# A fused decoder layer: the start of its scan stage, taken one batch at a time

## The chip, the core and the metric

One NeuronCore of a Trainium2 chip runs the whole kernel. The metric is the device time of one execution in microseconds; of the kernel before there are three runs and one profiled execution. The engines are TensorE (PE, matmuls, with weight loads as PEld), VectorE (DVE), ScalarE (ACT), GpSimd (POOL) and SyncE (SP), which here only issues DMAs. Each works through its own instructions in program order and waits on semaphores.

## What is computed

A decoder layer in three parts, each followed by x = layernorm(x + part(x)), for 2 batches of 256 tokens with 512 channels. The first part, a selective scan, is the one that the change touches:

```python
A = -jnp.exp(A_log)                                   # 512 x 16
xp = jnp.einsum('bld,rd->blr', x, x_proj_w)           # 16 + 16 + 16 columns
dt_in, B, C = xp[..., :16], xp[..., 16:32], xp[..., 32:]
dt = jax.nn.softplus(jnp.einsum('blr,dr->bld', dt_in, dt_proj_w) + dt_proj_b)
dA = jnp.exp(dt[..., None] * A)
dBx = dt[..., None] * B[:, :, None, :] * x[..., None]
h = dA_t * h + dBx_t                                  # over the 256 tokens
y = jnp.einsum('bdn,bn->bd', h, C_t)                  # + D * x
```

The second part is attention of 32 query heads over 8 key and value heads, whose keys and values come from a context of 2 x 512 tokens and from x itself; q and k are RMS-normed. The third part is a choice of 2 out of 8 experts, each a 512x512 matmul with a ReLU.

## The kernel before

Every engine's program is written out by hand, with its semaphores. float32 operands of the large matmuls are split into two float16 halves (hi and lo), and a product is the sum of three matmuls.

**The scan stage** works on channels in partitions and tokens along the free dimension. A step j (0 to 7) is one batch and 128 channels; each step has four quarters c of four states, so there are 32 quarters Q. For a quarter, ScalarE writes dA into PSUM (`exps`: one small Copy, four Exp), GpSimd writes dBx (`dBx`, a product of B, broadcast to all partitions, with u = dt*x), VectorE scans (`scan`) and multiplies by C in the same function; GpSimd then adds pairs (`pair_add`) and TensorE sums over states into y. Beside it, keys and values of the context are computed: TensorE's `ctx_block`, ScalarE's `k_square` and `k_high`, GpSimd's `rk_of` (with a `pow`), VectorE's `k_low`.

**The weights and the context** for those come in six groups of four tiles of 128x512 float32 (`pieces`, 1 MB each). Each tile is split into hi and lo: group 0 by VectorE (tiles 0 and 1: a cast and a subtraction each) and GpSimd (tiles 2 and 3: a conversion and a subtraction each); of groups 1 to 5 ScalarE makes the four highs (`split_high`), VectorE the lows of tiles 0 and 1 (of groups 1 to 4 from copies that TensorE's `bring` puts into PSUM) and GpSimd those of tiles 2 and 3.

**The preamble.** SyncE loads x transposed, 512 columns (both batches) in four DMAs by channels, then group 0. ScalarE issues the load of wx and eight small ones on its queue. TensorE projects both batches at once (L1107, 48x512), ScalarE copies the result to `xp_s`; SyncE writes B and C of both batches to a scratch in HBM and reads them back broadcast, in chunks of four states (`b_chunk`, `c_chunk`, 512 KB each, into `Bb` and `Cb`). TensorE makes dt before the softplus, of both batches, once all eight small loads are there (L1113). The softplus of a batch is made of max(v, 0) and of log1p(exp(-|v|)) with a correction: ScalarE does four Abs (`sp_abs`), then Exp, Ln, Exp over 1024 columns (`sp_logs`); VectorE does `sp_positive`, `sp_error`, `sp_correct`, and the sum `sp_sum`, which is the semaphore `dt_ready`. Batch 0's arrays lie in SBUF (`sp_e[0]`, `sp_l[0]`, `sp_r[0]`, `sp_u[0]`); of batch 1, `sp_e[1]` is the PSUM tensor POG. Both softpluses, except for batch 1's sum, stand ahead of the first scan. ScalarE's Relu at L641 make batch 1's max.

GpSimd's order around there is: its two splits of group 0, u(0), dBx(0,0), dBx(0,1), the lows of group 1, dBx(0,2), those of group 2, dBx(0,3), u(1), dBx(1,0), those of group 3, `pair_add(0, 0)`, those of group 4, three dBx, and so on. Tile names in the trace: RB and RA are the two large areas of SBUF, kTc and Vc_hi, Vc_lo the places of the context's keys and values, which at first hold arriving groups and softplus arrays; SR and POG are PSUM.

Of the kernel before, what the change touches and what calls it, by code (L numbers as in the profile page):

```python
# [7 lines left out]
ALU = mybir.AluOpType  # L8
# [43 lines left out]
def decoder_layer(nc, xT, pieces, wx, wdt, dtb, alog, dskip, qnw, knw, wa, wb,  # L52
                  wg, bg, be, scratch, out):
    ctx = ExitStack()
    with ctx:
# [125 lines left out]
        def ring(n):  # L181
# [29 lines left out]
        x_ld = [sem(f"x_ld{c}") for c in range(HC)]  # L211
# [5 lines left out]
        N_SMALL = 8  # L217
# [3 lines left out]
        def _(sp):  # L221
            for c in range(HC):
                sp.dma_start(xT_s[:, c, :], xT[c * P:(c + 1) * P, :]).then_inc(x_ld[c], 16)
# [27 lines left out]
            c_chunk(0, 3)  # L251
            group(4)
            group(5)

            def turn_k(j, blk):

                sp.wait_ge(S["k_lo"], 2 * j + blk + 1)
                if j == 0 and blk == 0:
                    sp.wait_ge(S["split_v"], 8)
                    sp.wait_ge(S["split_p"], 8)  # L260
# [80 lines left out]
        def _(pool):  # L341
# [174 lines left out]
        def _(act):  # L516
            act.dma_start(wx_s, wx.rearrange("(c p) r -> p c r", p=P)).then_inc(S["ld_wx"], 16)
            small = [(wdt_s[0:DTR, :], wdt), (dtb_s[:, :], dtb),
                     (A_s[:, :], alog), (dsk_s[:, :], dskip), (qkw[:, :], qnw), (knw_s[:, :], knw),
                     (wg_s[:, :, :], wg.rearrange("(c p) e -> p c e", p=P)), (bg_s[:, :], bg.partition_broadcast(P))]  # L520
            assert len(small) == N_SMALL
            for dst, src in small:
                act.dma_start(dst, src).then_inc(S["ld_small"], 16)
            act.preload_act_table_set("natural_log_exp_and_others")
            act.wait_ge(S["xp_mm"], 1)
            act.activation(xp_s[0:48, :], PS[1][0:48, 512:1024], ACT.Copy).then_inc(S["xp_sb"], 1)
            act.wait_ge(S["ld_small"], 16 * N_SMALL)
# [21 lines left out]
            act.wait_ge(S["zc_ready"], 1)  # L549

# [61 lines left out]
            def ctx_kv(Q):  # L612
# [866 lines left out]
```

## Time and profile before

| | us |
|---|---|
| median of 3 runs | 817.36 |
| lowest and highest | 814.48, 819.73 |
| the profiled execution, whole | 816.66 |
| its span on the core | 814.8 |
| PE busy | 734.9 (90%) |
| DVE busy | 604.4 (74%) |
| ACT busy | 474.3 (58%) |
| POOL busy | 395.8 (49%) |

The scan stage ends at about 173 us, keys and values of x follow until about 242 us, then attention and the experts, in which TensorE is the busiest. The change touches instructions of the first 65 us only. Times in the rows count from the start of the span; "idle before" is time in which the engine had nothing to run, with what ended it.

### The profile page before, as it was taken

The numbers are of one execution on the slowest core, as the hardware profiler recorded it, in microseconds if no ns is written. First come the engines' busy times: TensorE is split into PE (matmuls) and PEld (weight loads), VectorE is DVE, ScalarE is ACT, GpSimd is POOL, SyncE is SP. The second block draws the span as 40 slices with busy tenths as digits, with TensorE's granted clock in tenths as the row PEclk, the third lists the DMA queues.
The fourth block names the chain that finished last, engine by engine and source line by source line (L and its number), as shares of the span: only waits on it lengthen the run. The fifth ranks groups of instructions, "written<-read, shape, count | busy, mean of one in ns | idle before, by whom it ended". The sixth has DMA issues, their size and how long they took to land.

```text
span 814.8 us, 15408 instructions
## 1 busy us (share of the span) xinstructions
PE 734.9 (90%) x5448; PEld 452.3 (56%) x5448; DVE 604.4 (74%) x997; ACT 474.3 (58%) x1054; POOL 395.8 (49%) x347
## 2 busy tenths in 40 slices
PE   4578888889998999999999799999999998989995
PEld 2144444554455666766766566766666666544442
DVE  4987999984338877876976766976876868457665
ACT  4857686764547775774765664764756757223221
POOL 2799999944114334333531522531551444048881
PEclk8599999999999999999999899999999999999998
DMA  7702642116256896886885966984975987711311
GB/s 262 317 1 52 156 88 43 26 27 155 31 161 140 143 188 125 142 167 119 172 153 99 171 127 120 169 151 97 196 160 85 184 161 143 161 53 54 101 52 51
DMA packets 246457, 101.91 MB, mean 125 GB/s; under 512 B 230048, under 2 KB 230112, under 8 KB 245488
## 3 DMA queue, kind: packets, MB, share of 16 engines
q1 hardware_dynamic: 244432, 100.76, 58.1%
q8 instruction: 45, 0.74, 0.4%
q10 hardware_dynamic: 1952, 0.19, 0.2%
q14 instruction: 28, 0.23, 0.1%
HBM read 43.18 MB, written 1.11 MB: 54 GB/s over the span
## 4 chain that ended last, share of the span: by engine, by line
PE 46%; DVE 27%; issue 11%; POOL 7%; ACT 7%; DMA 2%; ACTq 1%; DVEq 0%; POOLq 0%
PE SR L1415 9%; PE POG L1273 9%; PE POG L1312 6%; DVE mx L976 6%; DVE SR L863 5%; PE POG L1249 5%; PE SR L1288 4%; PE SR L1123 3%; PE POG L1123 3%; POOL RB L399 3%; PE SR L1291 2%; PE POG L1259 2%; DVE RA L956 2%; DVE RB L956 2%; DVE RA L945 2%
## 5 line engine op out<-in xcount | busy, mean ns | idle before, releaser
L715 ACT ACTIVATE RB<-SR,negb,cq 128x768 f32<-128x768 f32 x128 | 126.9, 991 | 135.5 <-DVE negb L983 134.0
L477 POOL TENSOR_TENSOR cq<-ssq,half 128x4 f32<-128x4 f32 x32 | 32.4, 1014 | 270.2 <-DVE ssq L950 270.2
L418 POOL TENSOR_TENSOR RB<-RB 128x512 f16<-128x512 f32 x96 | 128.8, 1342 | 8.0
L976 DVE TENSOR_REDUCE mx<-SR 128x1 f32<-128x768 f32 x128 | 121.5, 949 | 6.1 <-PE SR L1291 6.1
L1288 PE MATMUL SR<-kTc,RA 128*128 (+1 forms) x384 | 105.7, 385 | 5.2 <-issue 4.2
L1312 PE MATMUL POG<-RA,RB 128*128 128x128 f16 x768 | 106.9, 221 | 0.0
L1312 PE MATMUL POG<-RA,Vc_hi 128*128 128x128 f16 x1024 | 94.0, 221 | 3.2 <-DVE RA L961 2.8
L1415 PE MATMUL SR<-RB 128*128 128x512 f16 x384 | 85.2, 384 | 2.8 <-DVE RB L890 1.7
L416 POOL TENSOR_SCALAR RB<-RB 128x512 f16<-128x512 f32 x96 | 76.2, 794 | 23.8 <-PE SR L1415 15.7
L1312 PEld LDWEIGHTS POG<-RA,Vc_hi 128*128 (+1 forms) x1024 | 74.5, 101 | 19.1 <-issue 3.8
L1249 PE MATMUL POG<-RB 128*128 128x512 f16 x360 | 82.6, 379 | 1.9 <-POOL RB L418 1.5
L956 DVE SCALAR_TENSOR_TENSOR RB<-RB,rl 128x768 f16<-128x768 f32 x64 | 81.9, 1280 | 0.7 <-ACT RB L699 0.7
L1273 PE MATMUL POG<-RB,RA 128*128 128x512 f16 x336 | 77.1, 379 | 0.0
L399 POOL TENSOR_TENSOR RB<-RB,Vc_lo 128x1024 f32<-128x1024 f32 x32 | 74.9, 2353 | 0.6
L863 DVE TENSOR_TENSOR_SCAN SR<-SR,RB 128x1024 f32<-128x1024 f32 x32 | 73.2, 2288 | 1.4 <-POOL RB L399 0.8
L956 DVE SCALAR_TENSOR_TENSOR RA<-RB,rl,RA 128x768 f16<-128x768 f32 x64 | 69.6, 1088 | 0.6 <-ACT RA L699 0.6
L945 DVE SCALAR_TENSOR_TENSOR RA<-POG,qkw,RA 128x512 f16<-128x512 f32 x30 | 22.5, 751 | 58.3 <-ACT RA L691 58.3
L1415 PEld LDWEIGHTS SR<-RB 128*128 128x128 f16 x384 | 37.7, 99 | 49.2 <-issue 5.7
L1291 PE MATMUL SR<-RB,RA 128*128 (+1 forms) x384 | 64.1, 276 | 0.2 <-issue 0.2
L1312 PEld LDWEIGHTS POG<-RA,RB 128*128 (+1 forms) x768 | 60.0, 99 | 0.1
L699 ACT ACTIVATE RA<-RB,rl 128x768 f16<-128x768 f32 x64 | 59.1, 924 | 0.0
L699 ACT ACTIVATE RB<-RB,rl 128x768 f16<-128x768 f32 x64 | 59.0, 923 | 0.0
(148 smaller groups left out, 1282.8 us busy)
## 6 DMA issues: line engine op xcount, KB each, us to landing
RB<-wa SPq DMA_DIRECT2D x48, 256.0 KB, 4.2
RB<-wb SPq DMA_DIRECT2D x48, 256.0 KB, 4.0
RB<-scratch SPq DMA_DIRECT2D x16, 512.0 KB, 5.2
kTc<-pieces SPq DMA_DIRECT2D x4, 1024.0 KB, 8.6
RA<-be SPq DMA_DIRECT2D x1, 2048.0 KB, 7.8
RB<-xT SPq DMA_DIRECT2D x4, 256.0 KB, 3.8
Vc_hi<-pieces SPq DMA_DIRECT2D x1, 1024.0 KB, 17.7
RB<-pieces SPq DMA_DIRECT2D x1, 1024.0 KB, 19.6
```

The lines of the kernel that those rows point to most:

```text
L399: pool.tensor_tensor(Wset[j % 2][c].rearrange("p (n t) -> p n t", n=NPC), Bb[:, c * NPC:(c + 1) * NPC, :], ub, ALU.mult).then_inc(S["dBx_r ...
L418: last = pool.tensor_tensor(w[1][:, c, :], f[:, c, :], w[0][:, c, :], ALU.subtract)
L699: act.activation(phl[r][:, 0:KL], Pb[(s - 1) % RING], ACT.Copy, scale=rl[:, k:k + 1]).then_inc(S["p_hi"], 1)
L715: act.activation(Pb[s % RING], ring(ph + s)[0], ACT.Exp, scale=cq[:, h, t:t + 1], bias=negb[:, s:s + 1], accum_out=lsum[:, s:s + 1]).then_ ...
L863: dve.tensor_tensor_scan(scn[c % 2], scn[c % 2], W[c], 0.0, ALU.mult, ALU.add).then_inc(S["h_ready"], 1)
L956: dve.scalar_tensor_tensor(phl[r][:, KL:2 * KL], Pb[r], rl[:, k:k + 1], phl[r][:, 0:KL], ALU.mult, ALU.subtract).then_inc(S["p_lo"], 1)
L976: dve.reduce_max(mx[:, s:s + 1], ring(ph + s)[0], AX.X).then_inc(S["mx_done"], 1)
L1249: last = pe.matmul(bank[:, :], wA[w][:, c, h * HD:(h + 1) * HD], xh[a][:, c, :], start=(m == 0), stop=(m == 11))
L1273: last = pe.matmul(bank[:, :], oT[a][:, h, t * P:(t + 1) * P], wB[w][:, h, :], start=(h == 0 and (a, w) == PASS[0]), stop=(h == GRP - 1 an ...
L1288: pe.matmul(at_c, q[a][:, h, t * P:(t + 1) * P], kTc[w][:, g, b * SC:(b + 1) * SC], start=(m == 0), stop=(m == 2))
L1312: last = pe.matmul(PO[:, t * P:(t + 1) * P], v, pt[r][:, a * KT + k, :], start=(m == 0), stop=(m == 3 * KT - 1))
L1415: last = pe.matmul(fbank[t], xh[a][:, c, t * P:(t + 1) * P], w[l][:, c, :], start=(m == 0), stop=(m == 11))
```

## The change

- x is loaded in three DMAs: batch 0 in two (128 x 2 x 256 each), then batch 1 in one.
- TensorE projects batch 0 alone (`xp(0)`, 256 columns), computes its dt (`dt_in(0)`), and then does the same for batch 1. For dt it waits for wdt and dtb only (`ld_dt`).
- Of the small loads wdt, dtb and alog stay on ScalarE's queue; the other five move to SyncE's, behind group 0. The write of B and C to the scratch is one DMA for each batch, batch 1's ahead of group 4; group 1 now stands behind the first three chunks and group 2 next to it.
- `sp_abs` and `sp_positive` wait for dt by pairs of channel groups instead of for all four.
- The exponential of A_log stands behind batch 0's logs on ScalarE, and A's sign behind batch 0's sum on VectorE.
- ScalarE's logs of batch 1 stand behind `exps(0, 0)`; VectorE's `sp_error(1)` and `sp_correct(1)`, and the products qkw and dsk, behind the first scan.
- All four tiles of group 0 are split by GpSimd.
- Counts that semaphores are compared with follow (`split_v` two less, `split_p` two more); some waits are added so that buffers that are used twice stay ordered.

```diff
@@ SyncE
-            for c in range(HC):
-                sp.dma_start(xT_s[:, c, :], xT[c * P:(c + 1) * P, :]).then_inc(x_ld[c], 16)
+            for k, (c0, c1, b) in enumerate(((0, 2, 0), (2, 4, 0), (0, 4, 1))):
+                sp.dma_start(xT_s[:, c0:c1, b * SX:(b + 1) * SX],
+                             xT[c0 * P:c1 * P, b * SX:(b + 1) * SX].rearrange("(c p) t -> p c t", p=P)).then_inc(x_ld[k], 16)
...
             group(0)
-            sp.wait_ge(S["xp_sb"], 1)
-            for b in range(NB):
+            small = [(dsk_s[:, :], dskip), (qkw[:, :], qnw), (knw_s[:, :], knw),
+                     (wg_s[:, :, :], wg.rearrange("(c p) e -> p c e", p=P)), (bg_s[:, :], bg.partition_broadcast(P))]
...
+            for dst, src in small:
+                sp.dma_start(dst, src).then_inc(S["ld_small"], 16)
+
+            def bc_out(b):
+                sp.wait_ge(S["xp_sb"], b + 1)
                 sp.dma_start(scratch[b], xp_s[DTR:DTR + 2 * NS, b * SX:(b + 1) * SX]).then_inc(S["bc_out"], 16)
-            group(1)
-            sp.wait_ge(S["bc_out"], 32)
+
+            bc_out(0)
+            sp.wait_ge(S["bc_out"], 16)
             b_chunk(0, 0)
             c_chunk(0, 0)
             b_chunk(0, 1)
+            group(1)
+            c_chunk(0, 1)
             group(2)
-            c_chunk(0, 1)
...
@@ GpSimd, split(g)
+                if g == 0:
+                    pool.wait_ge(pc_ld[g], 16)
+                    for k in range(GRP_LD):
+                        hi_lo(stg[g][:, k, :], pc[0][:, k, :], pc[1][:, k, :], S["split_hi_p"], k, S["split_p"])
+                    return
                 for k in (2, 3):
-                    if g == 0:
-                        pool.wait_ge(pc_ld[g], 16)
-                        hi_lo(stg[g][:, k, :], pc[0][:, k, :], pc[1][:, k, :], S["split_hi_p"], k - 2, S["split_p"])
-                        continue
@@ ScalarE
-            small = [(wdt_s[0:DTR, :], wdt), (dtb_s[:, :], dtb),
-                     (A_s[:, :], alog), (dsk_s[:, :], dskip), (qkw[:, :], qnw), (knw_s[:, :], knw),
-                     (wg_s[:, :, :], wg.rearrange("(c p) e -> p c e", p=P)), (bg_s[:, :], bg.partition_broadcast(P))]
-            assert len(small) == N_SMALL
-            for dst, src in small:
-                act.dma_start(dst, src).then_inc(S["ld_small"], 16)
+            act.dma_start(wdt_s[0:DTR, :], wdt).then_inc(S["ld_dt"], 16)
+            act.dma_start(dtb_s[:, :], dtb).then_inc(S["ld_dt"], 16)
+            act.dma_start(A_s[:, :], alog).then_inc(S["ld_alog"], 16)
...
+            xp_evac(0)
             sp_abs(0)
             sp_logs(0)
+            xp_evac(1)
+            act.wait_ge(S["ld_alog"], 16)
+            act.activation(A_s[:, :], A_s[:, :], ACT.Exp).then_inc(S["A_exp"], 1)
             sp_abs(1)
-            sp_logs(1)
...
             exps(0, 0)
+            sp_logs(1)
             for c in range(HC):
                 act.activation(dt_s[:, HC + c, :], dtp[1][c], ACT.Relu, bias=dtb_s[:, c:c + 1]).then_inc(S["sp_max"], 1)
-            act.wait_ge(S["qkw_ready"], 2)
@@ VectorE
             sp_sum(0)
-            sp_error(1)
-            sp_correct(1)
+            dve.wait_ge(S["A_exp"], 1)
+            dve.tensor_scalar(A_s[:, :], A_s[:, :], -1.0, None, ALU.mult).then_inc(S["A_ready"], 1)
...
                 scan(j, c)
                 if Q == 0:
+                    dve.wait_ge(S["ld_small"], 16 * N_SMALL)
+                    dve.tensor_tensor(qkw[:, :], qkw[:, :], knw_s[:, :], ALU.mult).then_inc(S["qkw_ready"], 1)
+                    dve.tensor_scalar(dsk_s[:, :], dsk_s[:, :], 1.0, None, ALU.add).then_inc(S["qkw_ready"], 1)
+                    sp_error(1)
+                    sp_correct(1)
                     sp_sum(1)
@@ TensorE
-            for b in range(NB):
+
+            def xp(b):
+                for c in range(HC):
+                    if b:
+                        pe.wait_ge(x_ld[2], 16)
+                    elif c % 2 == 0:
+                        pe.wait_ge(x_ld[c // 2], 16)
+                    last = pe.matmul(PS[1][0:48, 512:512 + SX], wx_s[:, c, :], xT_s[:, c, b * SX:(b + 1) * SX],
+                                     start=(c == 0), stop=(c == HC - 1))
+                last.then_inc(S["xp_mm"], 1)
...
+            xp(0)
+            pe.wait_ge(S["ld_dt"], 32)
+            dt_in(0)
+            xp(1)
+            dt_in(1)
```

Two orders carry the prediction. First VectorE, from its first instruction to the second scan (L863, SCALAR_TENSOR_TENSOR with `dA_ready`, is the scan; Vc_hi and RB are batch 0's softplus arrays, POG and x batch 1's). Before, from the start:

```order
L783 TENSOR_TENSOR qkw<-qkw,knw_s 128x1 [waits ld_small]
...
L773 CAST RA<-kTc 128x512 [waits pc_ld0]
...
L797 TENSOR_SCALAR A_s<-A_s 128x64 [waits A_exp]
...
L806 TENSOR_SCALAR Vc_hi<-RB 128x1024 [waits sp_exp]
...
L828 TENSOR_TENSOR RB<-RB 128x1024 [waits sp_max,sp_v]
L806 TENSOR_SCALAR Vc_hi<-POG 128x1024 [waits sp_ln,sp_exp]
...
L822 TENSOR_TENSOR POG<-x,POG 128x1024 [waits sp_v]
L863 SCALAR_TENSOR_TENSOR SR<-SR,RB 128x1024 [waits dBx_ready,dA_ready]
L866 TENSOR_TENSOR RB<-SR,RB 128x1024 [waits cb_ld0,h_ready]
L828 TENSOR_TENSOR RB<-RB,POG 128x1024 [waits sp_max,sp_v]
```

and of the change, the same stretch from batch 0's chain on:

```order
L811 TENSOR_SCALAR Vc_hi<-RB 128x1024 [waits sp_exp]
L813 SCALAR_TENSOR_TENSOR Vc_hi<-Vc_hi,RB 128x1024 [waits sp_v]
L825 TENSOR_TENSOR Vc_hi<-Vc_hi,Vc_lo 128x1024 [waits sp_inv,sp_diff]
L827 TENSOR_TENSOR RB<-RB,Vc_hi 128x1024 [waits sp_v]
L833 TENSOR_TENSOR RB<-RB 128x1024 [waits sp_max,sp_v]
L840 TENSOR_SCALAR A_s<-A_s 128x64 [waits A_exp]
L868 SCALAR_TENSOR_TENSOR SR<-SR,RB 128x1024 [waits dBx_ready,dA_ready]
L871 TENSOR_TENSOR RB<-SR,RB 128x1024 [waits cb_ld0,h_ready]
L921 TENSOR_TENSOR qkw<-qkw,knw_s 128x1 [waits ld_small]
...
L811 TENSOR_SCALAR Vc_hi<-POG 128x1024 [waits sp_ln,sp_exp]
...
L827 TENSOR_TENSOR POG<-x,POG 128x1024 [waits sp_v]
L833 TENSOR_TENSOR RB<-RB,POG 128x1024 [waits sp_max,sp_v]
```

The casts of group 0 are gone, A's sign has moved behind batch 0's sum, and batch 1's chain has moved from ahead of the first scan to behind it.

Second ScalarE, from batch 0's logs to the first `split_high` (L538 to L542 are Exp, Ln, Exp, L558 and L561 are `exps`, L641 the Relu, L600 `split_high`). Before:

```order
L542 ACTIVATE Vc_lo<-RB 128x1024 [waits sp_ln]
L533 ACTIVATE POG<-SR,dtb_s 128x256 [waits dtl_mm]
...
L538 ACTIVATE POG<-POG 128x1024 [waits sp_abs]
L540 ACTIVATE x<-POG 128x1024 [waits sp_exp]
L542 ACTIVATE Vc_lo<-x 128x1024 [waits sp_ln]
L558 ACTIVATE SR<-zero 128x4 [waits dt_ready,zc_ready,A_ready]
...
L641 ACTIVATE RB<-SR,dtb_s 128x256 x4
L558 ACTIVATE SR<-zero 128x4 [waits dt_ready,qkw_ready]
...
L600 ACTIVATE RA<-kTc 128x512 [waits pc_ld1]
```

and of the change:

```order
L554 ACTIVATE Vc_lo<-RB 128x1024 [waits sp_ln]
L539 ACTIVATE RB<-SR 48x256 [waits xp_mm]
L561 ACTIVATE A_s<-A_s 128x64 [waits ld_alog]
L545 ACTIVATE POG<-SR,dtb_s 128x256 [waits dtl_mm,ld_dt]
...
L574 ACTIVATE SR<-zero 128x4 [waits xp_sb,dt_ready,zc_ready,A_ready]
...
L550 ACTIVATE POG<-POG 128x1024 [waits sp_abs]
L552 ACTIVATE x<-POG 128x1024 [waits sp_exp]
L554 ACTIVATE Vc_lo<-x 128x1024 [waits sp_ln]
L662 ACTIVATE RB<-SR,dtb_s 128x256 x4
L574 ACTIVATE SR<-zero 128x4 [waits dt_ready]
...
L620 ACTIVATE RA<-kTc 128x512 [waits pc_ld1]
```

Batch 1's three logs have moved from ahead of `exps(0, 0)` (the L558 that waits for `A_ready`) to behind it, ahead of the Relu and the first `split_high`.

## Rows read from the trace of the kernel before

**Rows 1.** The page's header.

```profile
span 814.8 us, 15408 instructions
```

**Rows 2.** Busy time by stretch: stretch, length, busy us (instructions) by engine, clock, DMA.

```profile
33.20:64.00 30.80, 24.54 (x95) 12.81 (x95) 24.96 (x20) 16.65 (x52) 29.68 (x20) 0.82 0.09 36
64.00:173.00 109.00, 90.71 (x507) 52.86 (x504) 106.90 (x121) 83.13 (x307) 100.79 (x57) 0.98 0.31 68
```

**Rows 3.** Timeline, 34 to 66 us: start, duration, instruction, idle before and releaser.

```profile
34.51 2.27 POOL L372 TENSOR_TENSOR RA<-kTc,RA 128x512 f16<-128x512 f32 x2 [0.66 <-ACT RA L600]
...
63.58 2.18 ACT L579 ACTIVATE RA<-POG,rk 128x128 f16<-128x128 f32 x8 [8.73 <-POOL rk L382]
...
64.76 2.16 DVE L840 SCALAR_TENSOR_TENSOR RA<-POG,rk,RA 128x128 f16<-128x128 f32 x8 [5.55 <-ACT RA L579]
```

**Rows 4.** Timeline of TensorE and ScalarE, 4 to 23 us.

```profile
4.07 4.96 PE L1107 MATMUL SR<-RB,Vc_lo 128*48 128x512 f32 x8 [4.07 <-DMA Vc_lo<-wx]
...
9.07 0.59 ACT L526 ACTIVATE RB<-SR 48x512 f32<-48x512 f32 x1 [2.33 <-PE SR L1107]
...
10.86 4.49 PE L1113 MATMUL SR<-RB 16*128 16x256 f32 x16 [1.82 <-DMA bg_s<-bg]
...
12.85 1.57 ACT L533 ACTIVATE RB<-SR,dtb_s 128x256 f32<-128x256 f32 x4 [1.85 <-PE SR L1113]
...
14.46 1.06 ACT L538 ACTIVATE RB<-RB 128x1024 f32<-128x1024 f32 x1
...
22.71 0.18 ACT L558 ACTIVATE SR<-zero 128x4 f32<-128x4 f32 x1 [0.41 <-DVE RB L828]
```

**Rows 5.** Timeline of GpSimd, 9 to 48 us.

```profile
9.95 0.62 POOL L359 TENSOR_SCALAR RA<-kTc 128x512 f16<-128x512 f32 x1 [8.09 <-DMA kTc<-pieces]
...
22.67 0.73 POOL L389 TENSOR_TENSOR Vc_lo<-RB 128x256 f32<-128x256 f32 x1 [9.00 <-DVE RB L828]
23.48 4.66 POOL L399 TENSOR_TENSOR RB<-RB,Vc_lo 128x1024 f32<-128x1024 f32 x2
29.27 2.27 POOL L372 TENSOR_TENSOR RA<-kTc,RA 128x512 f16<-128x512 f32 x2 [1.13 <-ACT RA L600]
...
42.35 2.27 POOL L372 TENSOR_TENSOR RA<-kTc,RA 128x512 f16<-128x512 f32 x2
...
46.89 1.16 POOL L372 TENSOR_TENSOR RA<-Vc_hi,RA 128x512 f16<-128x512 f32 x1
```

**Rows 6.** Timeline of VectorE, 16 to 34 us.

```profile
16.88 0.68 DVE L806 TENSOR_SCALAR Vc_hi<-RB 128x1024 f32<-128x1024 f32 x1
...
21.37 1.23 DVE L828 TENSOR_TENSOR RB<-RB 128x1024 f32<-128x1024 f32 x1
...
27.43 2.29 DVE L863 TENSOR_TENSOR_SCAN SR<-SR,RB 128x1024 f32<-128x1024 f32 x1
...
33.23 2.29 DVE L863 TENSOR_TENSOR_SCAN SR<-SR,RB 128x1024 f32<-128x1024 f32 x1
```

**Rows 7.** Timeline of VectorE and GpSimd, 9 to 16 us.

```profile
11.78 0.61 POOL L359 TENSOR_SCALAR RA<-kTc 128x512 f16<-128x512 f32 x1
11.82 0.85 DVE L773 CAST RA<-kTc 128x512 f16<-128x512 f32 x1
...
14.15 0.41 DVE L773 CAST RA<-kTc 128x512 f16<-128x512 f32 x1
14.60 0.69 DVE L775 TENSOR_TENSOR RA<-kTc,RA 128x512 f16<-128x512 f32 x1
```

**Rows 8.** Timeline of VectorE and GpSimd, 744 to 750 us.

```profile
746.74 1.16 POOL L418 TENSOR_TENSOR RB<-RB 128x512 f16<-128x512 f32 x1
747.15 1.30 DVE L1071 TENSOR_TENSOR x<-x,RA 128x512 f32<-128x512 f32 x1
...
747.87 1.06 POOL L416 TENSOR_SCALAR RB<-RB 128x512 f16<-128x512 f32 x1
```

**Rows 9.** SyncE's load of B's first chunk (L229, issued at 11.7).

```profile
DMA to landing us min/median/max: 5.2/5.2/5.2
```

More of the change, by code:

```diff
@@ L210, in decoder_layer @@
             "o_dma", "pool_waited")}
-        x_ld = [sem(f"x_ld{c}") for c in range(HC)]
+        x_ld = [sem(f"x_ld{k}") for k in range(3)]
         k_tx = [sem(f"k_tx{k}") for k in range(2)]
@@ L216, in decoder_layer @@
         cb_ld = [sem(f"cb_ld{c}") for c in range(NCH)]
-        N_SMALL = 8
+        N_SMALL = 5
         block = ctx.enter_context(nc.Block())
@@ L251, in _ @@
             c_chunk(0, 3)
+            bc_out(1)
             group(4)
             group(5)
+            sp.wait_ge(S["bc_out"], 32)
             def turn_k(j, blk):
@@ L258, in turn_k @@
                 if j == 0 and blk == 0:
-                    sp.wait_ge(S["split_v"], 8)
-                    sp.wait_ge(S["split_p"], 8)
+                    sp.wait_ge(S["split_v"], 6)
+                    sp.wait_ge(S["split_p"], 10)
                 if j < CT:
@@ L386, in u_of @@
                 pool.wait_ge(S["dt_ready"], b + 1)
+                if j == 0:
+                    pool.wait_ge(S["xp_mm"], NB)
                 if j:
@@ L568, in k_square @@
                     act.wait_ge(S["k_sq"], 2 * j + blk - 1)
+                else:
+                    act.wait_ge(S["bc_out"], 32)
                 for h in range(4):
@@ L593, in x_skip @@
                 b, i = j // HC, j % HC
+                if j == 0:
+                    act.wait_ge(S["qkw_ready"], 2)
                 act.activation(xd[:, :], xT_s[:, i, b * SX:(b + 1) * SX], ACT.Copy, scale=dsk_s[:, i:i + 1])\
@@ L619, in ctx_kv @@
                     if r == 0:
-                        act.wait_ge(S["split_v"], 10)
-                        act.wait_ge(S["split_p"], 10)
+                        act.wait_ge(S["split_v"], 8)
+                        act.wait_ge(S["split_p"], 12)
                     ctx_v_high(r, 0)
@@ L793, in both_splits @@
                     .then_inc(S["split_v"], 2)
-            splits(0)
-            dve.wait_ge(S["A_exp"], 1)
-            dve.tensor_scalar(A_s[:, :], A_s[:, :], -1.0, None, ALU.mult).then_inc(S["A_ready"], 1)
             def sp_error(b):
@@ L1104, in _, with dt_in @@
             pe.wait_ge(S["ld_wx"], 16)
-            for c in range(HC):
-                pe.wait_ge(x_ld[c], 16)
-                last = pe.matmul(PS[1][0:48, 512:1024], wx_s[:, c, :], xT_s[:, c, :], start=(c == 0), stop=(c == HC - 1))
-            last.then_inc(S["xp_mm"], 1)
-            pe.wait_ge(S["xp_sb"], 1)
-            pe.wait_ge(S["ld_small"], 16 * N_SMALL)
-            for b in range(NB):
+            def xp(b):
[7 more added lines that the diff above has]
+                last.then_inc(S["xp_mm"], 1)
+            def dt_in(b):
+                pe.wait_ge(S["xp_sb"], b + 1)
                 for c in range(HC):
@@ L1166, in split_groups @@
             def split_groups(n):
-                pe.wait_ge(S["split_v"], 2 * n)
-                pe.wait_ge(S["split_p"], 2 * n)
+                pe.wait_ge(S["split_v"], 2 * n - 2)
+                pe.wait_ge(S["split_p"], 2 * n + 2)
             def bring(g):
@@ L1187, in _ @@
                     if j == 1:
-                        pe.wait_ge(S["split_v"], 10)
+                        pe.wait_ge(S["split_v"], 8)
                     y_sum(j - 1, 0)
```

31 lines of the change are left out of this document (12 added, 19 removed).

## Prediction

> **What bounds the kernel now.** I read three views in this order. First the header of the page: the span is 814.8 us [rows 1]; the profiled execution took 816.66 us, so 1.86 us lie around the span, and it stands 0.70 us under the 817.36 us median of the three runs. Second, the busy time by stretch, to see who carries a gain on [rows 2]. From 64 to 173 us VectorE is busy for 106.90 of 109.00 us, so whatever the start gains or loses reaches the later stages as a shift of VectorE's work. Between 33.2 and 64 us it is GpSimd (29.68 of 30.80 us) that is full, not VectorE (24.96). Third, the chain of waits and the timeline say where that run of GpSimd begins and ends [rows 3]: it starts split(2) at 34.51 us, released by ScalarE after 0.66 us idle, and does not rest until the `pow` of rk; ScalarE sat idle for 8.73 us until that `pow` let it make k's high halves at 63.58, and VectorE 5.55 us for those. So, as far as this change reaches, the length of the program is set by **when GpSimd gets into its run**, and VectorE has several us to spare before 64 us.
>
> What sets GpSimd's entry is ScalarE, whose queue after the first dt is exps(0,0) at 22.71 [rows 4], four Relu, exps(0,1), split_high(1). GpSimd starts split(1) at 29.27, 1.13 us after being free [rows 5], and 6.56 us after exps(0,0). Call the start of exps(0,0) X; before, X = 22.71.
>
> **The part ahead of X, edit by edit** [rows 4].
> - *Projection of one batch.* Before, TensorE took 4.07 to 9.03 for eight passes of 512 columns, and ScalarE copied from 9.07 for 0.59. Eight passes of 256 columns are half of 4.96, 2.5 us, if all halves, and up to 3.4 if the slow pace of the first passes lasts; I take 3.3, so 7.4, and 0.4 for the copy of 48x256 (half of 0.59 and all of it are the ends): 7.9. The start stays at 4.07, where the wait is for wx.
> - *Small loads on another queue.* From 9.66 to 10.86 TensorE waited for the eighth small load. It now waits for wdt and dtb alone, issued second and third: dt_in(0) at 8.0 in place of 10.86.
> - *Abs by pairs.* The first batch's four matmuls took 10.86 to 12.85, and the Abs ran until 14.42. Now the first pair of Abs starts after 1.0 us, the second at 10.0 and ends at 10.8. Exp (1.06) ends at 11.9, Ln at 13.0, Exp(-) at 14.1; before, the first Exp started at 14.46, so ScalarE gains 3.6 us.
> - *VectorE's chain*, sp_error, sp_correct and sp_sum of batch 0, took 16.88 to 22.60: one operation of 0.68 and four of 1.23 us, with gaps [rows 6]. Started at 11.9, with the wait for Exp(-), it would end at 17.85, and the sign of A, which now stands behind it and for which exps(0,0) waits (about 0.2 us), at 18.1. **Alone, that gives X = 18.1.**
>
> **What GpSimd does beside it.** It now splits all four tiles of group 0: four conversions (0.62) and four subtractions (1.16), back to back from 9.95 [rows 5]. Alone they would end at 17.3. But the rows show the two engines taking turns. VectorE's cast of 11.82, just after GpSimd's conversion of 11.78, took 0.85 us against 0.41 with GpSimd idle [rows 7]. Late in the kernel the same happens in both directions [rows 8]: VectorE's x+r, two inputs in SBUF, began at 747.15 inside GpSimd's subtraction and ended at 748.45, 0.55 behind that one's end (747.90), taking 1.30 against the 0.69 of the 128x512 operation in rows 7; GpSimd's next conversion took 1.06 in place of 0.62. All five operations of the first softplus's chain read SBUF only, and before, GpSimd had nothing to do in that time. So I let them alternate: a conversion costs 0.55, a subtraction 1.1, VectorE's first 0.57, its others 1.1.
>
> GpSimd's second conversion ends at 12.4; then VectorE 12.97, subtraction 14.07, VectorE 15.17, conversion 15.7, VectorE 16.8, subtraction 17.9, VectorE 19.0, conversion 19.55, VectorE's sum 20.65 (dt of batch 0, before at 22.60), last subtraction 21.75. The sign of A comes ahead of that last one (X = 20.9) or behind it (21.95). No row shows so small an operation of its kind beside GpSimd; the nearest by kind, one input and the output in SBUF, is the cast that waited [rows 7], so I take **X = 21.95**.
> The Trainium skill (SBUF — State Buffer, Who interferes with whom) says that `tensor_scalar` on VectorE can take the port pair that it shares with GpSimd, and that the later of the two then blocks for all of the other: by that rule the sign waits and X is 21.95 too, without it the sum below is 1.05 us lower; the cast's row agrees with the rule, the sign itself no row shows.
>
> **Behind X.** ScalarE's queue now has batch 1's three logs between exps(0,0) and the Relu: 3 x 1.06 us, less the overlap at their joints 3.15. So split(1) on GpSimd starts at X + 6.56 + 3.15 = 31.65 (before 29.27). From there to being free for split(2) it took 33.85 - 29.27 = 4.58 us, and then it waited 0.66 us for ScalarE, whose exps(0,2) had waited for the first scan. That scan is now early enough, so the 0.66 go: split(2) at 31.65 + 4.58 = 36.23 against 34.51, **+1.7 us** on the run that sets the end.
>
> VectorE: GpSimd is free at 21.75, u takes 0.8 and dBx 2.4, so scan 0 starts at 25.0 (before 27.43 [rows 6]). From scan 0 to scan 1 it took 33.23 - 27.43 = 5.8 us; now four operations of batch 1's softplus that stood between 22.60 and 27.43 (4.8) and 0.3 for qkw and dsk come on top: scan 1 at 35.9, 2.7 later than before. Is that covered? Its product is there 3.6 later, 39.5; exps(0,3) and three tiles of split_high(3) take 3.4: 42.9. GpSimd asks at 42.35 + 1.7 = 44.05 [rows 5]: 1.1 to spare, and about as much for split(4), asked for 4.5 us (46.89 - 42.35), or one scan, later. It is covered, and the 5.55 us of rows 3 take the rest. That group 0's splits are gone from VectorE is worth nothing in itself: it now waits there.
>
> The loads cost the sum nothing: B's first chunk landed at 11.7 + 5.2 = 16.9 [rows 9] and is wanted at 22.6. Sum: 816.66 + 1.7 = 818.4; on the median's scale 817.36 + 1.7, so **819.0**.
>
> **The rivals.**
> - *No taking of turns* (X = 18.1): split(2) starts at 18.1 + 6.56 + 3.15 + 4.58 = 32.4, 2.1 us early: 815.3. Scan 1 would be at 31.9, early enough. Against it stand rows 7 and 8. It decides below X = 20.2. Chance 0.18.
> - *The first scan sets the end.* Without turns it starts at 21.0, 6.4 us early; carried on whole: 811. Against it: 5.1 us of work are put between scan 0 and scan 1. Chance 0.07.
> - *Slower by more: late B.* The scratch write now queues behind group 0 and five small loads of many short rows; before, it left with the queue empty. If B's first chunk lands over 5.7 us later than 16.9, each further us is one on the run; at 8 late, 2.3 more: 821.4. VectorE over 1.1 us later at scan 1 than I say would do the same. Chance 0.10.
> - *Nothing*, the gain ahead of X cancelling the logs behind it (X = 20.2): 817.4. Chance 0.05.
>
> **How the numbers follow.** The forecast has 0.60, from +0.6 (X = 20.9) to +2.2, so 818 to 819.6. The three runs lie 2.9 below to 2.4 above their median. From the no-turns case (815.3) to the late-B case (821.4), each with some 1.7 of that scatter: 813.5 to 823. About 1% (8 us) is what a measurement of this kernel can tell from no change, and no case reaches it; faster 0.04, same 0.93, slower 0.03 leave a little for causes that I don't see.
>
> **What would show it.** In the changed kernel: xp copied at 7.4, the first softplus's Exp at about 10.9; VectorE's SBUF operations between 12 and 21 us at 1.6 to 2.3 us in place of 1.23, and GpSimd's subtractions there near 2 (turns); exps(0,0) at 21.95, three logs right behind it, split(1) 9.7 us after X; scan 0 at 25, scan 1 at 36; k's high halves at 65.3 in place of 63.58. Exps(0,0) near 18 would refute the turns, GpSimd waiting for B's chunks my view of the loads, and VectorE or ScalarE as releaser of split(3) my sum.

## The result, and the profile after

The changed kernel took 818.94 us (median of 22 runs, 817.11 to 823.68), the kernel before 817.08 (22 runs, 813.79 to 819.73) in the same comparison. The ratio is 1.0034, 95% interval 1.0021 to 1.0048: slower by 2.8 us (1.7 to 3.9), which is within 1%. The ratio is an estimate from the runs and not the quotient of the medians, which lie 1.86 us apart; of the kernel before 8 of 22 runs lie below 816, of the changed one none below 817. Among the runs of the experiments below, one of two_late_highs took 1287.19 us at a granted clock of 0.55 and is left out of its numbers. The profiled execution's span stands against [rows 1]; the page's header of the kernel after:

```profile
span 816.6 us, 15430 instructions
```

The busy time by stretch (columns as in [rows 2]) shows the same limits as before. From 33.2 to 64 us GpSimd is full (30.33 of 30.80 us), and VectorE has come nearer to it (24.96 before, 28.18 now), since batch 1's second softplus now lies there; behind 64 us VectorE is full, 1.9 us less of it than before because it starts that stretch later.

```profile
33.20:64.00 30.80, 22.63 (x93) 11.22 (x94) 28.18 (x23) 17.34 (x52) 30.33 (x20) 0.89 0.14 58
64.00:173.00 109.00, 88.98 (x501) 52.58 (x500) 105.03 (x120) 82.47 (x305) 101.75 (x58) 0.98 0.31 68
```

**The part ahead of X.** Timeline of TensorE and ScalarE of the kernel after, which answers [rows 4] (L1122 projection, L539 its copy, L1129 dt_in, L545 Abs, L550 the first Exp, L574 the start of exps(0,0)):

```profile
4.24 3.65 PE L1122 MATMUL SR<-RB,Vc_lo 128*48 128x256 f32 x8 [4.24 <-DMA Vc_lo<-wx]
7.92 0.38 ACT L539 ACTIVATE RB<-SR 48x256 f32<-48x256 f32 x1 [3.82 <-PE SR L1122]
8.44 3.75 PE L1129 MATMUL SR<-RB 16*128 16x256 f32 x8 [0.56 <-ACT RB L539]
...
10.59 0.84 ACT L545 ACTIVATE RB<-SR,dtb_s 128x256 f32<-128x256 f32 x2 [2.29 <-PE SR L1129]
...
13.10 1.06 ACT L550 ACTIVATE RB<-RB 128x1024 f32<-128x1024 f32 x1
...
22.30 0.18 ACT L574 ACTIVATE SR<-zero 128x4 f32<-128x4 f32 x1 [2.81 <-DVE A_s L840]
```

The first Exp begins 1.36 us earlier than before (14.46), but X, the start of exps(0,0), is 22.30 against 22.71: 0.95 us of the gain is lost between them. Timeline of VectorE and GpSimd in that place, which answers [rows 6, 7] (L811 to L833 the softplus's chain, L840 the sign of A, L370 and L372 GpSimd's conversion and subtraction of group 0):

```profile
14.19 0.69 DVE L811 TENSOR_SCALAR Vc_hi<-RB 128x1024 f32<-128x1024 f32 x1 [0.21 <-ACT RB L550]
14.24 1.11 POOL L370 TENSOR_SCALAR RA<-kTc 128x512 f16<-128x512 f32 x1
14.91 1.51 DVE L813 SCALAR_TENSOR_TENSOR Vc_hi<-Vc_hi,RB 128x1024 f32<-128x1024 f32 x1
...
15.44 2.00 POOL L372 TENSOR_TENSOR RA<-kTc,RA 128x512 f16<-128x512 f32 x1
...
16.46 2.06 DVE L825 TENSOR_TENSOR Vc_hi<-Vc_hi,Vc_lo 128x1024 f32<-128x1024 f32 x1
...
17.41 1.59 POOL L370 TENSOR_SCALAR RA<-kTc 128x512 f16<-128x512 f32 x1
...
18.55 1.51 DVE L827 TENSOR_TENSOR RB<-RB,Vc_hi 128x1024 f32<-128x1024 f32 x1
19.08 2.00 POOL L372 TENSOR_TENSOR RA<-kTc,RA 128x512 f16<-128x512 f32 x1
20.10 2.06 DVE L833 TENSOR_TENSOR RB<-RB 128x1024 f32<-128x1024 f32 x1
22.09 0.18 DVE L840 TENSOR_SCALAR A_s<-A_s 128x64 f32<-128x64 f32 x1
```

While one engine is in an operation the other's waits, and then the roles change (VectorE's 1.51 us end 1.07 us behind GpSimd's conversion, GpSimd's 2.00 us end 1.02 behind that, and so on): the 1.23 us operations of [rows 6] take 1.51 behind a conversion and 2.06 behind a subtraction, GpSimd's 1.16 becomes 2.00.

**Behind X.** Timeline of GpSimd of the kernel after, splits 1 to 3 (answers [rows 5]):

```profile
31.88 2.27 POOL L384 TENSOR_TENSOR RA<-kTc,RA 128x512 f16<-128x512 f32 x2 [4.17 <-ACT RA L620]
...
36.41 2.28 POOL L384 TENSOR_TENSOR RA<-kTc,RA 128x512 f16<-128x512 f32 x2
...
44.25 2.27 POOL L384 TENSOR_TENSOR RA<-kTc,RA 128x512 f16<-128x512 f32 x2
```

The same timeline on VectorE, scan 0 and scan 1 (answers [rows 6]):

```profile
25.49 2.30 DVE L868 TENSOR_TENSOR_SCAN SR<-SR,RB 128x1024 f32<-128x1024 f32 x1 [3.22 <-POOL RB L413]
...
36.48 2.29 DVE L868 TENSOR_TENSOR_SCAN SR<-SR,RB 128x1024 f32<-128x1024 f32 x1
```

And k's high halves on ScalarE, k's low halves and scan(1,3) on VectorE (answers [rows 3]):

```profile
65.48 2.18 ACT L597 ACTIVATE RA<-POG,rk 128x128 f16<-128x128 f32 x8 [5.70 <-POOL rk L394]
66.66 2.16 DVE L845 SCALAR_TENSOR_TENSOR RA<-POG,rk,RA 128x128 f16<-128x128 f32 x8 [2.69 <-ACT RA L597]
...
69.34 2.30 DVE L868 TENSOR_TENSOR_SCAN SR<-SR,RB 128x1024 f32<-128x1024 f32 x1 [0.52 <-ACT SR L577]
```

Split(1) starts 2.6 us later than before, having waited 4.17 us for ScalarE's high halves; split(2) and split(3) waited for nothing, each 1.9 later. K's high halves are 1.9 later (65.48 against 63.58), and VectorE still waited 2.69 us for them. So the loss at the end of GpSimd's run is 1.9 us, where +1.7 was predicted.

### The profile page after: what moved, and what is told of

The parts are those of the page before. It is cut to its first block, busy times and chain, and to the rows that moved or that the text cites. A ratio compares the mean times of both kernels' runs of the same rounds, so it can differ in the third digit from the quotient of the medians.

```text
span 816.6 us, 15430 instructions
## 1 busy us (share of the span) xinstructions
PE 734.7 (90%) x5456; PEld 452.4 (55%) x5456; DVE 601.6 (74%) x993; ACT 474.3 (58%) x1055; POOL 402.7 (49%) x351
## 4 chain that ended last, share of the span: by engine, by line
PE 47%; DVE 25%; issue 10%; ACT 8%; POOL 7%; DMA 2%; DVEq 0%; ACTq 0%; POOLq 0%
PE SR L1438 9%; PE POG L1296 9%; PE POG L1335 6%; DVE mx L986 6%; DVE SR L868 5%; PE POG L1272 5%; PE SR L1311 4%; PE SR L1146 3%; POOL RB L413 3%; PE POG L1146 3%; PE SR L1314 2%; PE POG L1282 2%; DVE RA L966 2%; DVE RB L966 2%; DVE RA L955 2%
## 5 line engine op out<-in xcount | busy, mean ns | idle before, releaser
L1438 PE MATMUL SR<-RB 128*128 128x512 f16 x384 | 83.5, 379 | 2.8 <-DVE RB L895 1.7
```

Of the source, the lines that this page charges most:

```text
L1438: last = pe.matmul(fbank[t], xh[a][:, c, t * P:(t + 1) * P], w[l][:, c, :], start=(m == 0), stop=(m == 11))
```

## Experiments

Each was run together with the kernel before on its chip: after_again, two_late, logs_ahead and warm on one (before: 816.60), highs, order_back, split_back and two_late_highs on a second (816.65), the last two on a third (817.45). Times are medians of 12 runs (11 of two_late_highs, 22 of after); a ratio is to the kernel before, with its 95% interval. The places are the starts, in one profiled execution, of exps(0,0) (X), split(1), scan 1, k's high halves and scan(1,3), from which on VectorE hardly rests.

| kernel | median | ratio | X | split(1) | scan 1 | k high | scan(1,3) |
|---|---|---|---|---|---|---|---|
| before | 816.60 to 817.45 | 1 | 22.71 | 29.27 | 33.23 | 63.58 | 67.44 |
| after | 818.94 | 1.0034 (1.0021 to 1.0048) | 22.30 | 31.88 | 36.48 | 65.48 | 69.34 |
| after_again | 817.71 | 1.0021 (1.0003 to 1.0038) | 21.48 | 31.05 | 35.59 | 64.64 | 68.49 |
| two_late | 816.12 | 0.9994 (0.9979 to 1.0010) | 20.41 | 29.99 | 35.02 | 63.62 | 67.48 |
| logs_ahead | 818.46 | 1.0023 (1.0010 to 1.0037) | 22.30 | 28.84 | 35.57 | 63.99 | 67.84 |
| warm | 818.83 | 1.0029 (1.0014 to 1.0045) | 21.48 | 31.06 | 35.59 | 64.67 | 68.53 |
| split_back | 817.30 | 1.0007 (0.9989 to 1.0025) | 22.13 | 31.70 | 36.31 | 65.29 | 69.14 |
| order_back | 815.95 | 0.9983 (0.9967 to 0.9999) | 22.42 | 28.97 | 32.46 | 62.59 | 66.44 |
| highs | 814.85 | 0.9984 (0.9965 to 1.0002) | 22.99 | 28.34 | 38.00 | 62.17 | 66.02 |
| two_late_highs | 815.61 | 0.9980 (0.9964 to 0.9996) | 24.32 | 29.33 | 37.88 | 62.96 | 67.36 |
| order_back_highs | 815.49 | 0.9979 (0.9960 to 0.9998) | 22.75 | 27.60 | 34.52 | 61.20 | 65.06 |
| before_highs | 815.10 | 0.9976 (0.9963 to 0.9989) | 22.18 | 27.57 | 32.69 | 61.17 | 65.02 |

**after_again** is the changed kernel once more, the yardstick for the others.

> The changed kernel as it is, so that the next three have it on the same chip. Every theory: about 1.003 of the kernel before, X (start of exps(0,0)) at 22.3, split(1) at 31.9, k's high halves at 65.5, scan 1 at 36.5.

It came out 0.21% slower than before, its marks 0.8 us earlier than in the first profile. There dt_in(0) took 1.96 us in place of 3.75 and the first Exp began at 11.32 in place of 13.10; yet of these 1.8 us X got 0.8, since this time the sign of A came behind a subtraction. The chain itself took 7.97 us both times (14.19 to 22.16, and here from the first line to 20.38). Timeline of after_again, VectorE and GpSimd:

```profile
12.41 0.69 DVE L811 TENSOR_SCALAR Vc_hi<-RB 128x1024 f32<-128x1024 f32 x1 [0.21 <-ACT RB L550]
...
18.87 1.51 DVE L833 TENSOR_TENSOR RB<-RB 128x1024 f32<-128x1024 f32 x1
19.40 2.00 POOL L372 TENSOR_TENSOR RA<-kTc,RA 128x512 f16<-128x512 f32 x1
20.31 1.14 DVE L840 TENSOR_SCALAR A_s<-A_s 128x64 f32<-128x64 f32 x1
```

**two_late**: GpSimd's tiles 2 and 3 of group 0 stand behind dBx(0,1), so that it is idle beside the chain.

```diff
-                    for k in range(GRP_LD):
+                    for k in range(2):
...
+            split_rest()    # tiles 2 and 3, behind dBx(0,1)
```

> GpSimd splits tiles 0 and 1 of group 0 where it did, tiles 2 and 3 behind dBx(0,1), where it waited 4.2 us for ScalarE. Theory of turns: GpSimd is done with the first two at 14.2, when VectorE's chain begins, so the chain's two-input operations take 1.23 us instead of 1.5 to 2.1, dt of batch 0 is ready at 20.0 and X = 20.2; split(1) at 29.8, k's high halves at 63.4, 2.1 us less than the changed kernel, about equal to the kernel before. Rival (the operations were slow for another reason, such as the loads that arrive at the same time): they stay at 1.5 to 2.1 us and X at 22.3, no gain.

Timeline of two_late, VectorE's chain, the sign and GpSimd's split(1):

```profile
15.01 1.22 DVE L818 SCALAR_TENSOR_TENSOR Vc_hi<-Vc_hi,RB 128x1024 f32<-128x1024 f32 x1
...
17.79 1.22 DVE L832 TENSOR_TENSOR RB<-RB,Vc_hi 128x1024 f32<-128x1024 f32 x1
...
20.19 0.19 DVE L845 TENSOR_SCALAR A_s<-A_s 128x64 f32<-128x64 f32 x1
...
29.99 2.27 POOL L384 TENSOR_TENSOR RA<-kTc,RA 128x512 f16<-128x512 f32 x2 [0.53 <-ACT RA L625]
```

The same operations on the same data run at their old 1.22 us, although dt_in(0) was slow here too (3.75 us), and X comes 1.9 us earlier than in the first profile of the changed kernel. The turns are shown as the cause of the loss ahead of X. By the medians 1.6 us of time come back against after_again (2.1 expected), though the two intervals just overlap.

**split_back**: tiles 0 and 1 of group 0 on VectorE ahead of the chain, as before the change.

```diff
+                if g == 0:
+                    dve.wait_ge(pc_ld[g], 16)
+                    dve.tensor_copy(pc[0][:, at, :], stg[g][:, k, :]).then_inc(S["split_hi_v"], 1)
...
+            splits(0)
```

> One part undone: tiles 0 and 1 of group 0 split by VectorE, ahead of its first softplus, as before; GpSimd has tiles 2 and 3 only; everything else of the change stays. Theory: VectorE's two casts and subtractions take turns with GpSimd's from 10.1 to 13.7, and its chain then runs without turns, max(v,0) 13.7 to 15.4, chain to 21.1: X = 21.4, within 0.3 us of the changed kernel, and the total the same within 0.5 us. So moving the splits gained nothing that the turns did not take back. Rival (turns cost more than the splits themselves): 1 us or more under the changed kernel.

Timeline of split_back, VectorE and GpSimd at group 0:

```profile
11.50 0.98 DVE L795 TENSOR_TENSOR RA<-kTc,RA 128x512 f16<-128x512 f32 x1
12.03 1.47 POOL L372 TENSOR_TENSOR RA<-kTc,RA 128x512 f16<-128x512 f32 x1
12.40 1.37 DVE L793 CAST RA<-kTc 128x512 f16<-128x512 f32 x1
```

The turns have moved ahead of the chain: the 0.41 us cast of [rows 7] takes 1.37. The chain then ran at 1.22, but X (22.13) was 0.7 later than expected, because group 0 landed only at 11.04. Against the first profile of the changed kernel, in which dt_in(0) was as slow as here (3.75 us), X is 0.17 earlier, and against after_again the intervals overlap: where tiles 0 and 1 are split makes no difference that these runs can tell.

**warm**: five matmuls of the identity ahead of the projection, to bring TensorE to its faster pace.

```diff
+            pe.wait_ge(S["const_ready"], 2)
+            for _ in range(5):
+                pe.matmul(POG[:, 0:P], ident[:, :], ident[:, :], start=True, stop=True)
```

> Five 128x128 float32 matmuls of the identity, into a PSUM tensor that nobody uses yet, ahead of the projection (1.5 to about 4.2 us); all else as in the changed kernel. Theory (TensorE's slow pace in the first batch's matmuls is the start-up half clock, 0.43 us for 256 columns): the projection ends near 6.1 instead of 7.9, the first batch's dt takes 2.0 instead of 3.75, the softplus's Exp starts at 9.8 instead of 13.1. The chain then meets all eight of GpSimd's splits, so of these 3.3 us only about 2 reach X: 20.3, and the total falls by 2. Rival (pace set by the form of the matmul, with 48 or 16 rows): no change in either.

Timeline of warm, TensorE's projection and dt_in(0):

```profile
4.16 2.19 PE L1125 MATMUL SR<-RB,Vc_lo 128*48 128x256 f32 x8
8.41 1.99 PE L1132 MATMUL SR<-RB 16*128 16x256 f32 x8 [2.06 <-DMA dtb_s<-dtb]
```

The projection fell from 3.65 to 2.19 us, so its pace is not set by the form of the matmul, and nothing came of it: dt_in(0) began at 8.41 as ever, now held by the small load of dtb, which landed 6.6 us after its issue. The expectation of a gain fails on a wait right behind the old one.

**logs_ahead**: ScalarE's three logs of batch 1 go back ahead of exps(0,0); VectorE's part stays behind scan 0.

```diff
+            sp_logs(1)
             def exps(j, c):
...
             exps(0, 0)
-            sp_logs(1)
```

> One part undone: ScalarE's three logs of batch 1 stand ahead of exps(0,0) again, in ScalarE's 2.8 us of waiting for A's sign. Theory (GpSimd's run sets the end, and ScalarE sets its start): X moves from 22.3 to 22.65, but split(1) comes 6.56 us after it, at 29.2 instead of 31.9, and k's high halves at 62.9: 2.6 us less than the changed kernel, 0.7 less than the one before. Rival (the second scan, late by the second softplus behind the first, sets the end): scan 1 stays at 36.5 and so does the total, 1.003 of before.

Timeline of GpSimd's splits 1 to 3 and, between them, ScalarE's exps(0,3):

```profile
28.84 2.27 POOL L384 TENSOR_TENSOR RA<-kTc,RA 128x512 f16<-128x512 f32 x2 [2.06 <-ACT RA L621]
...
33.38 2.26 POOL L384 TENSOR_TENSOR RA<-kTc,RA 128x512 f16<-128x512 f32 x2
...
39.21 0.18 ACT L575 ACTIVATE SR<-zero 128x4 f32<-128x4 f32 x1 [6.16 <-DVE RB L871]
...
42.64 2.27 POOL L384 TENSOR_TENSOR RA<-kTc,RA 128x512 f16<-128x512 f32 x2 [1.40 <-ACT RA L621]
```

Split(1) and split(2) came 2.2 us earlier than in after_again (2.7 expected), but only 0.65 us reached k's high halves, and the time shows nothing of it (818.46 against 817.71, with intervals that overlap). Scan 1 still starts at 35.6 behind batch 1's softplus; its product frees exps(0,3), split_high(3) stands behind that in ScalarE's queue, and split(3) waits 1.40 us. The prediction had put this cover at 1.1 us; I had left it out of this expectation.

**highs**: logs_ahead, and ScalarE makes the high halves of the next chunk ahead of its exponentials.

```diff
             for Q in range(QUARTERS):
                 ctx_k_high(Q)
+                if Q < 4:
+                    split_high(Q + 1)
                 if Q + 1 < QUARTERS:
                     exps((Q + 1) // NCH, (Q + 1) % NCH)
-                if Q < 4:
-                    split_high(Q + 1)
```

> logs_ahead, and in the first four quarters ScalarE's split_high(Q + 1) ahead of the next exps instead of behind it. In logs_ahead GpSimd's 2.2 us were half lost again because split_high(3) stood behind exps(0,3), which waits for the second scan's product. Theory (that is where they went): GpSimd no longer waits for ScalarE, except 0.3 us for the first tiles of group 1 at 27.1; it reaches k's high halves at 60.7, VectorE's work (which has 4.5 us of waiting in it between scan 1 and 66 us) then ends last, and the total is 2.7 to 4 us under the changed kernel, 0.996 to 0.998 of it. Rival (ScalarE's order there does not matter, VectorE's second scan has the last word from now on): as logs_ahead, 1.002 of before.

The view of waits of highs, GpSimd's whole waiting for high halves from 24 to 66 us (total, times, longest):

```profile
POOL RA L384 <- ACT RA L621: 0.2, 1, 0.2
```

Its timeline where k's halves are made, on ScalarE and VectorE:

```profile
62.17 2.17 ACT L598 ACTIVATE RA<-POG,rk 128x128 f16<-128x128 f32 x8 [2.56 <-POOL rk L394]
62.58 1.22 DVE L871 TENSOR_TENSOR RB<-SR,RB 128x1024 f32<-128x1024 f32 x1
63.72 2.15 DVE L845 SCALAR_TENSOR_TENSOR RA<-POG,rk,RA 128x128 f16<-128x128 f32 x8
```

The queue order was what stopped logs_ahead: without it the run ends 1.8 us earlier than there, and the time falls by 3.6 us (3.2 by the ratios, whose intervals do not meet). K's high halves come 1.5 us later than expected (60.7): X was 22.99 here, behind dt_in(0) at its slow pace (3.77 us). VectorE now makes k's low halves with no wait, right behind a product: here both engines end together.

**order_back**: the whole second softplus ahead of exps(0,0) and scan 0 again, the rest of the change kept.

```diff
+            sp_logs(1)        # ScalarE, ahead of exps(0, 0)
...
+            sp_error(1)       # VectorE, ahead of scan 0
+            sp_correct(1)
...
-                    sp_error(1)
-                    sp_correct(1)
```

> One part undone whole: batch 1's logs on ScalarE and sp_error(1), sp_correct(1) on VectorE ahead of the first scan again, as before the change; everything else of the change stays. Theory: X = 22.3 to 22.7, scan 0 at 26.1 (24.6 in the changed kernel), but scan 1 at 31.9 (35.6 there, 33.2 before), split(2) at 33.4, no wait for ScalarE at split(3), k's high halves at 62.5; 1.1 us under the kernel before, 0.9987 of it. So the preamble's gain would pay once the moved softplus is put back. Rival (the early scan is worth its place): slower than the changed kernel, 1.003 or more.

Timeline of order_back, scan 1 on VectorE and k's high halves on ScalarE:

```profile
32.46 2.28 DVE L870 TENSOR_TENSOR_SCAN SR<-SR,RB 128x1024 f32<-128x1024 f32 x1
...
62.59 2.17 ACT L598 ACTIVATE RA<-POG,rk 128x128 f16<-128x128 f32 x8 [6.82 <-POOL rk L394]
```

Scan 1 is back at 32.46 and k's high halves are at 62.59, 1.0 earlier than before the change and 2.1 earlier than in after_again; the ratio goes from 1.0021 to 0.9983. This is the moved softplus's price, shown by undoing it alone: with the turns still in place (VectorE's chain has operations of 1.51 and 2.06 us here too), the rest of the change costs nothing. Two_late took away the turns alone and also came back to the time of before, within its interval: in these runs the loss goes when either of the two is undone.

**two_late_highs** joins two_late and highs.

> two_late and highs together, the candidate for the fastest: no turns in the softplus's chain, logs of batch 1 ahead of exps(0,0), highs of the groups ahead of the exps. Theory: dt of batch 0 at 19.5 to 20.4, scan 0 at 22.6 to 23.6, scan 1 at 33.6 to 34.6, GpSimd without waits from 20 us, k's high halves near 61.6; 3 to 4 us under the changed kernel and 2 under the kernel before, 0.9975 of it. Rival (VectorE's work is one block from scan 0 on, so only scan 1's time counts): 1 us under the kernel before.

Its ratio came out as expected (0.9980 against 0.9975), but it was no better than highs (815.61 against 814.85, ratios 0.9980 and 0.9984). Without turns VectorE could have started scan 0 earlier, but dt_in(1) ran at its slow pace (3.78 us), the logs behind it ended late, and exps(0,0), which stands behind them here, did not start before 24.32; VectorE waited 5.79 us for it. The two gains don't add in these runs.

**order_back_highs and before_highs** put the queue edit of highs on order_back and, alone, on the kernel before.

> The changed kernel with batch 1's second softplus (logs, error, correction) back ahead of the first scan, as before the change, and with ScalarE's high parts of chunk Q+1 ahead of its exponentials for the first four quarters. Theory (what sets the end is when GpSimd gets into its run of splits; the preamble of batch 0 brings that forward, the moved second softplus pushed it back): split(1) at X + 6.2, near 28.5, and no later split waits for ScalarE, so split(2) starts near 33.0, k's high halves near 60.9 where the changed kernel has 65.48 and the kernel before 63.58; 2.7 us less than before, near 814. Rival (the exponentials, now behind the splits' high parts, delay the scans and VectorE becomes the end): scan 1 near 35 and the gain at k's high halves kept to under 1 us, near 815.5 to 816.6.

> The kernel before, with one edit alone: ScalarE makes the high parts of chunk Q+1 ahead of its exponentials for the first four quarters. Theory: split(1) no longer waits 1.13 us and split(2) no longer 0.66 us for ScalarE, so GpSimd's run ends about 1.8 us earlier, k's high halves near 61.8 in place of 63.58, near 815. The rest of what order_back_highs gives, about 0.9 us, is then the preamble's own. Rival (the preamble is worth more than that, because without it VectorE's scans, now started later, end last): k's high halves not before 63.

Timeline of order_back_highs, GpSimd's splits 1 and 2 and k's high halves:

```profile
27.60 2.27 POOL L384 TENSOR_TENSOR RA<-kTc,RA 128x512 f16<-128x512 f32 x2
...
32.14 2.27 POOL L384 TENSOR_TENSOR RA<-kTc,RA 128x512 f16<-128x512 f32 x2
...
61.20 2.17 ACT L598 ACTIVATE RA<-POG,rk 128x128 f16<-128x128 f32 x8 [3.24 <-POOL rk L394]
```

The same of before_highs:

```profile
27.57 2.26 POOL L372 TENSOR_TENSOR RA<-kTc,RA 128x512 f16<-128x512 f32 x2
...
32.10 2.27 POOL L372 TENSOR_TENSOR RA<-kTc,RA 128x512 f16<-128x512 f32 x2
...
61.17 2.18 ACT L579 ACTIVATE RA<-POG,rk 128x128 f16<-128x128 f32 x8 [6.86 <-POOL rk L382]
```

Both are faster than the kernel before, by 0.21% and 0.24%, and alike within their intervals. Neither shows a wait of GpSimd for ScalarE's high halves at splits 1 and 2. My 0.9 us for the preamble's own worth is not there: u, GpSimd's first work on dt, began at 22.12 with the new preamble (dt_in(0) slow again, 3.75 us) and at 22.14 with the old one. Of the 2.4 us that before_highs gained at k's high halves, 1.13 + 0.66 are the waits taken away and 0.53 the earlier u (22.67 in [rows 5]).

## Why the prediction was right

The sign, the size and the mechanism held. That 819.0 and 818.94 lie so close is partly luck: the forecast started from the 817.36 of three runs, where 22 runs have 817.08, so that the medians moved by 1.86 us and the ratio by 2.8, where 1.7 was forecast. The sum ahead of X held in part because errors in it offset each other.

- *What bounds the kernel*: held. K's high halves moved by 1.9 us and scan(1,3) by 1.9 (67.44 to 69.34) with GpSimd's entry into its run. Over the kernels of the table, the scan(1,3) mark and the ratio go roughly the same way, with misses of up to 1.6 us (two_late_highs has the mark of before and is 1.6 us faster, logs_ahead is 0.65 us earlier than after_again there and no faster, split_back 0.65 later and no slower).
- *Projection*: 3.3 taken, 3.65 measured; the copy at 7.92 in place of 7.4.
- *Abs by pairs*: **mis-sized**. "Now the first pair of Abs starts after 1.0 us" took dt_in(0) at the pace of before (four matmuls in 2.0 us). It ran at half of that (eight in 3.75) in the first profile, so the first Exp began at 13.10, 2.2 us late. In after_again it took 1.96 us, and the Exp began at 11.32, 0.4 late.
- *Turns*: held. VectorE's operations took 1.51 and 2.06 us where 1.6 to 2.3 was forecast from [rows 8], and GpSimd's subtractions 2.00. The chain with its turns took 7.97 us in both profiles, 0.8 less than the 8.75 forecast (11.9 to 20.65): its first operation was not held up, and the others were by a little less than priced.
- *The sign of A*: it took 0.18 us with GpSimd through (first profile) and 1.14 us behind a subtraction (after_again). The value chosen there, behind the subtraction, was right where the two met. The Trainium skill (SBUF — State Buffer, Who interferes with whom), by which the later of the two engines blocks, agrees: 1.14 us against 0.19 for the same instruction in two_late. The prediction found no row of so small an operation of this kind beside GpSimd. The trace of before does have one with two inputs: VectorE's 128x1 product qkw took 1.08 us from 10.74, beside GpSimd's subtraction of 10.66, and 0.15 in the changed kernel with GpSimd waiting.
- *The offset*: in the first profile the chain began 2.3 us late (14.19 for 11.9) and took 0.8 less. From dt of batch 0 to X it then took 0.14 us (22.16 to 22.30) where 1.30 was forecast, because GpSimd's last subtraction was through when the late sign came. 2.3 less 0.8 less 1.2 leaves the 0.35 us by which X was late. In after_again, 0.5 late less 0.8 less 0.2 makes X 0.5 early.
- *X*: 22.30 and 21.48 in two executions, on both sides of the 21.95 forecast.
- *Behind X*: held. Split(1) at X + 9.58 and X + 9.57 (9.7 forecast), split(2) at 36.41 (36.23) without a wait, scan 1 at 36.48 (35.9), split(3) at 44.25 (44.05) without a wait. That the moved logs cost their full length and the moved VectorE part nothing was right for the kernel as it stands; order_back shows that together they are the loss. Logs_ahead shows how thin the cover behind them was: with the run 2.2 us earlier it gave way.
- *Loads*: nothing, as said. SyncE issued the load of B's first chunk at 11.44, earlier than before (11.7), and nothing in the timeline waited for it.
- *Rivals*: "No taking of turns" is refuted by the rows, and two_late shows what X is when the turns are truly taken away: 20.41, behind a first Exp 2.3 us later than forecast, which leaves the 18.1 of that rival. "The first scan sets the end" and "late B" did not come.

What stays open is some of the size. The profiles move k's high halves by 1.9 and 1.1 us, the two comparisons give 2.8 us (1.7 to 3.9) and 1.7 us (0.2 to 3.1); what beyond 64 us adds to it, if anything, the profiles don't show. From scan(1,3) to the end of the span it is 747.4 us before, 747.3 in the first profile of the changed kernel and 747.7 in after_again, but 746.6 to 751.3 over all the profiled executions: this rest varies from one to the next by more than the change moved the mark, so a difference of 1 or 2 us in time rests on the many runs and never on one profile.

## What to carry to other kernels

Before an early stage is made faster, find the engine whose unbroken run of work sets the end and ask what releases its first instruction; work moved "behind" something on another engine's queue is free only if no release for that run stands behind it too. Work given to GpSimd beside a VectorE chain that reads SBUF is paid for by both, so put it where VectorE is idle or works in PSUM (batch 1's chain, with one input in PSUM, kept its 1.23 us beside GpSimd). And look at the order in which a queue that waits (ScalarE here) makes its products: putting the one that waits for nothing first gave 0.24% (before_highs), and the rebuilt preamble added nothing to it (order_back_highs, 0.21%).

## What the runs showed of the hardware

- VectorE and GpSimd, both reading SBUF, took turns instruction by instruction, and both lost: on VectorE 1.23 became 1.51 to 2.06 us, on GpSimd 1.16 became 2.00 and 0.62 became 1.06 to 1.59, a 128x64 operation of 0.19 us took 1.14, and a 128x1 product of 0.15 us took 1.08 beside a subtraction (kernel before) and 1.75 beside a 128x1024 product of GpSimd (order_back_highs). With one of its two inputs in PSUM the same 128x1024 operation kept its time, and so did GpSimd's two subtractions (2.27 us); timeline of the kernel after:

```profile
31.61 1.23 DVE L825 TENSOR_TENSOR POG<-POG,Vc_lo 128x1024 f32<-128x1024 f32 x1
31.88 2.27 POOL L384 TENSOR_TENSOR RA<-kTc,RA 128x512 f16<-128x512 f32 x2 [4.17 <-ACT RA L620]
32.88 1.23 DVE L827 TENSOR_TENSOR POG<-x,POG 128x1024 f32<-128x1024 f32 x1
```

- TensorE's first eight passes of 256 columns took 3.65 us with nothing ahead of them and 2.19 us behind five other matmuls; the same eight matmuls of dt_in(0) took 1.96 us in some executions and 3.75 in others of the same program. The granted clock read 1.00 in all four of these stretches, so it did not show the difference.
- The 2 KB load of dtb landed 4.0 and 4.2 us after its issue in the two kernels that issue all small loads from ScalarE's queue (before, before_highs), and 4.8 to 6.7 us in the ten profiled executions that issue five of them beside it from SyncE's. No run moved these loads alone, so the cause is not shown.
